# Half as many shared tiles between the steps of the last batch's chain, and their results copied by ScalarE

**Trace summary.** How to read it: one execution, slowest core, us unless ns; L and a number is a source line. 1 busy time by engine, 2 the same in 40 slices (tenths; PEclk the granted TensorE clock), 3 DMA queues, 4 the chain that set the end, 5 groups by cost and what they waited for, 6 DMA issues and landing times. The chain is left out here.

```text
span 1348.4 us, 23394 instructions
## 1 busy us (share of the span) xinstructions
PE 1078.4 (80%) x5315; PEld 616.3 (46%) x5316; DVE 911.1 (68%) x2123; ACT 571.9 (42%) x1467; POOL 780.5 (58%) x768
## 2 busy tenths in 40 slices
PE   5599558998988797787877798799999999999300
PEld 1355212333333333332323365488887888888200
DVE  4456367888989898989883555345555555556497
ACT  1345104666554556555656221144444444444100
POOL 0010004665598888979798765245555565555387
PEclk9899758999999989998979898899999999999755
DMA  6968994582838375656221684486555555554397
GB/s 145 174 242 279 210 111 83 74 127 43 110 93 151 80 160 91 149 103 122 82 86 65 250 340 141 161 290 188 165 170 167 165 167 169 171 164 136 141 424 308
DMA packets 121330, 219.07 MB, mean 162 GB/s; under 512 B 19673, under 2 KB 95024, under 8 KB 119108
## 3 DMA queue, kind: packets, MB, share of 16 engines
q1 hardware_dynamic: 97068, 157.39, 48.6%
q0 software_dynamic: 19968, 56.67, 11.7%
q10 hardware_dynamic: 4224, 4.19, 0.9%
HBM read 126.81 MB, written 95.56 MB: 165 GB/s over the span
## 5 line engine op out<-in xcount | busy, mean ns | idle before, releaser
L675 DVE TENSOR_REDUCE at_nm<-at_s 128x1 f32<-128x512 f32 x512 | 324.2, 682 | 66.1 <-PE at_s L1102 62.5
L1040 POOL TENSOR_TENSOR at_pr<-at_pr,weights 128x436 f32<-128x436 f32 (+1 forms) x256 | 286.8, 1122 | 133.7 <-ACT at_pr L945 129.1
L945 ACT ACTIVATE at_pr<-at_st 128x512 f32<-128x512 f32 x512 | 276.6, 598 | 185.8 <-PE at_st L1116 185.1
L1419 POOL DMA_INDIRECT y<-ex_y,ex_wi x224 | 220.3, 983 | 192.7 <-issue 111.5
L1102 PE MATMUL at_s<-weights 96*128 96x512 bf16 x512 | 209.0, 414 | 47.0 <-DVE at_nm L675 24.7
L1511 PE MATMUL ex_up<-weights,ex_xT 128*128 x896 | 234.9, 385 | 6.3 <-issue 6.1
L1055 POOL DMA_INDIRECT slots<-rt_rows,rt_slots x192 | 191.9, 1000 | 54.7 <-issue 39.3
L1116 PE MATMUL at_st<-weights 111*128 111x512 bf16 x512 | 199.1, 399 | 11.5 <-DVE rt_carry L932 10.8
L1511 PEld LDWEIGHTS ex_up<-weights,ex_xT 128*128 128x128 f32 x896 | 167.4, 191 | 42.1 <-issue 20.8
L1127 PE MATMUL at_o<-at_pr,at_vt 128*32 128x512 f32 x1024 | 145.3, 641 | 35.6 <-POOL at_pr L1040 35.5
L1440 ACT ACTIVATE ex_sg<-ex_up 128x128 f32<-128x128 f32 x224 | 62.1, 277 | 210.4 <-PE ex_up L1511 210.4
(11 more groups left out here) (155 smaller groups left out, 1277.9 us busy)
## 6 DMA issues: line engine op xcount, KB each, us to landing
ex_x<-slots SPq DMA_DIRECT2D x224, 160.0 KB, 2.4
weights<-parts SPq DMA_DIRECT2D x192, 128.0 KB, 7.6
weights<-y SPq DMA_DIRECT2D x8, 2304.0 KB, 20.4
parts<-pr_parts SPq DMA_DIRECT2D x8, 1536.0 KB, 5.7
weights<-in_experts SPq DMA_DIRECT2D x8, 1536.0 KB, 21.7
weights<-y SPq DMA_DIRECT2D x8, 768.0 KB, 22.2
slots<-rt_padrow SPq DMA_DIRECT2D x33, 160.0 KB, 16.5
pr_x<-in_x SPq DMA_DIRECT2D x8, 512.0 KB, 8.0
```

Source lines behind the costliest of these rows:

```text
L675: v.reduce_max(nm[:, j:j + 1], sp_[j % 3][:, :], X, negate=True).then_inc(c["mx"].sem, 1)
L945: s.activation(pr[k % 4][:, j, :], st_[m % 3][:, :], ACT.Exp).then_inc(c["ex"].sem, 1)
L1040: g_.tensor_tensor(pr[k % 4][:, :, lo:hi], pr[k % 4][:, :, lo:hi], near[:, h_:h_ + 2, at:at + hi - lo], ALU.mult).then_inc(c["mul"].sem, 1)
L1419: g.indirect_dma_start(sc["y"], bass.IndirectOffsetOnAxis(ap=wi[u][:, 1:2].bitcast(U32), axis=0), y[u % YR][:, :], None, bounds_check=NY - ...
```

**Starting point.**

| what | before |
| --- | --- |
| median of 3 runs | 1347.76 us (1346.24 to 1352.59) |
| the profiled execution's own time | 1350.22 us |
| its span | 1348.4 us |
| TensorE busy | 1078.4 us (80%) |
| VectorE busy | 911.1 us (68%) |
| ScalarE busy | 571.9 us (42%) |
| GpSimd busy | 780.5 us (58%) |
| mean granted clock of TensorE | 0.911 |

**Computes.**

```python
x = x + attention(layernorm(x), ctx)            # 16 heads, biased softmax, Wo
xf = layernorm(x).reshape(-1, 256)              # 4096 tokens
scores = sigmoid(xf @ gate_weight.T)            # 32 experts in 8 groups
sfc = scores + e_score_correction_bias          # best 4 groups, in them the best 6 experts
tw = scores[topk] / (scores[topk].sum() + 1e-20) * 2.5
routed = sum(tw_e * ((silu(xf @ g_e.T) * (xf @ u_e.T)) @ d_e.T))    # over the 6 chosen
sh = silu(xf @ shared_gate_w.T) * (xf @ shared_up_w.T)
out = x + routed + sh @ shared_down_w.T
```

**Patch.** A table gives the step at which each tile begins: the first ten tiles at steps 0, 2, ..., 18, the others at steps 20 to 41, so the tail has 44 steps and the chain keeps its step numbers. The copy of a tile's down product from PSUM into the accumulator goes from VectorE (`add_shared`, three steps after the tile's begin) to ScalarE (`shared_out`, two steps after it).

```diff
@@ -489,6 +489,8 @@
 
 
 TAIL_O, TAIL_ON, TAIL_COUNT, TAIL_WO, TAIL_STATS, TAIL_XN, TAIL_XT, TAIL_LG = 1, (3, 4), 5, (6, 7), 8, 10, (11, 12), 13
+TAIL_SPARSE = 10
+TAIL_AT = [2 * i if i < TAIL_SPARSE else TAIL_SPARSE + i for i in range(B * TB)]
 TAIL_CHOOSE_ON, TAIL_CHOOSE, TAIL_CHOOSE_STEPS, TAIL_COUNT_LAST = {0: 6, 1: 4, 2: 3, 3: 3}, range(14, 19), 4, 19
 
 
@@ -585,7 +587,11 @@
         block = es.enter_context(nc.Block())
         x_rows = a["x"].rearrange("(b t p) e -> b p t e", b=B, t=TB)
 
-        NTILE = B * TB
+        def tile_at(k):
+
+            return TAIL_AT.index(k) if k in TAIL_AT else None
+
+        TAIL_END = TAIL_AT[-1] + 3
 
         def pad(eng, experts):
 
@@ -734,11 +740,6 @@
                 v.scalar_tensor_tensor(h[u][:, :], sg[u][:, :], 1.0, up[u][:, 0, :], ALU.add, ALU.mult).then_inc(r["h"].sem, 1)
                 v.wait_ge(r["h"].sem, r["h"].value(b, 2 * t + 1))
                 v.scalar_tensor_tensor(h[u][:, :], h[u][:, :], 0.5, up[u][:, 1, :], ALU.mult, ALU.mult).then_inc(r["h"].sem, 1)
-
-            def add_shared(i):
-                b, t = i // TB, i % TB
-                v.wait_ge(r["dn"].sem, r["dn"].value(b, t + 1))
-                v.tensor_copy(acc[:, b, t, :], down[i % 2]).then_inc(r["base"].sem, 1)
 
             def choose(b):
 
@@ -895,7 +896,7 @@
                         divide(n, AT_O.index(k - 1))
 
             def tail():
-                for k in range(NTILE + 3):
+                for k in range(TAIL_END):
                     if k in TAIL_CHOOSE_ON:
                         choosing(B - 2, TAIL_CHOOSE_ON[k])
                     if k == TAIL_O + 1:
@@ -916,10 +917,8 @@
                     if k == TAIL_COUNT_LAST:
                         choosing(B - 1, 4)
                         tables()
-                    if 1 <= k <= NTILE:
-                        gate_hidden(k - 1)
-                    if k >= 3:
-                        add_shared(k - 3)
+                    if tile_at(k - 1) is not None:
+                        gate_hidden(tile_at(k - 1))
 
             for j in range(NH2):
                 row_max(0, j)
@@ -977,6 +976,11 @@
                 b, t, u = i // TB, i % TB, i % 2
                 s.wait_ge(r["up"].sem, r["up"].value(b, t + 1))
                 s.activation(sg[u][:, :], up[u][:, 0, :], ACT.Tanh, scale=0.5).then_inc(r["silu"].sem, 1)
+
+            def shared_out(i):
+                b, t = i // TB, i % TB
+                s.wait_ge(r["dn"].sem, r["dn"].value(b, t + 1))
+                s.copy(acc[:, b, t, :], down[i % 2]).then_inc(r["base"].sem, 1)
 
             def hT_out(i):
                 b, t = i // TB, i % TB
@@ -1010,17 +1014,16 @@
 
             def tail():
                 o_out(B - 1, 3)
-                for k in range(NTILE + 1):
+                for k in range(TAIL_END):
                     if k in TAIL_ON:
                         onT_out(B - 1, TAIL_ON.index(k))
                     if k in TAIL_XT:
                         xT_out(B - 1, TAIL_XT.index(k))
                     if k == TAIL_LG:
                         logits_exp(B - 1)
-                    if k < NTILE:
-                        gate_tanh(k)
-                    if k >= 1:
-                        hT_out(k - 1)
+                    for run, late in ((gate_tanh, 0), (hT_out, 1), (shared_out, 2)):
+                        if tile_at(k - late) is not None:
+                            run(tile_at(k - late))
 
             s.wait_ge(c["v_ones"], 2)
             for g in range(4):
@@ -1287,7 +1290,7 @@
                 values(B - 1, CH // 2 - 1)
                 t.wait_ge(c["ex"].sem, c["ex"].value(B - 1))
                 t.wait_ge(c["mx"].sem, c["mx"].value(B - 1))
-                for k in range(NTILE + 2):
+                for k in range(TAIL_END):
                     if k == TAIL_O:
 
                         o_back(B - 1, 3, lambda: t.wait_ge(c["on"].sem, c["on"].value(B - 1, 3)))
@@ -1307,12 +1310,9 @@
                         logits(B - 1)
                     if k == TAIL_COUNT_LAST:
                         count(B - 1, lambda: t.wait_ge(r["ex"].sem, r["ex"].value(B - 1)))
-                    if k < NTILE:
-                        shared_up(k)
-                    if 1 <= k <= NTILE:
-                        hidden_back(k - 1)
-                    if k >= 2:
-                        shared_down(k - 2)
+                    for run, late in ((shared_up, 0), (hidden_back, 1), (shared_down, 2)):
+                        if tile_at(k - late) is not None:
+                            run(tile_at(k - late))
 
             for j in range(NH2):
                 scores(0, j)
```

**Forecast.** The prediction took TensorE's end to bound the tail: tables 12 us earlier, about 26 us of shared work behind them, an end near 880 instead of 866.5; less the slack, experts about 10 us later, giving 1357 us (1350 to 1364).

**Effect.** The kernel now needs 0.71% more time.

The changed kernel took 1357.76 us in the median of 4 runs (1355.07 to 1362.96), the kernel before 1348.01 us beside it (1346.24 to 1352.59). The ratio is 1.0071 with a 95% interval of 1.0038 to 1.0104: slower by 0.7%, just under 10 us.

The account below looks back on a forecast made before the run.

Parts of the forecast that it names:

- two ends compete: Tail before the experts: pad stores end at 870.1 us, TensorE at 866.5; little more than 3 us can be won.
- The slack: At the old tail's end: TensorE stands about 3.5 us behind the pad stores, subtracted before the experts' later start.
- the tables come 12 us earlier: In the tail's chain: the tables were estimated to be ready 12 us earlier than before.
- about 26 us of shared work moves behind them: On TensorE behind the tables: about 26 us of shared tile work was to be done there.
- 3 us at the count of the second last batch: At that count: a tile's transposes on TensorE wait about 3 us behind VectorE's chain pieces.
- 4 around residual and statistics: Around the residual and the statistics: a tile's transposes wait 4 us behind VectorE's chain pieces.
- 4 to 5 in the choice: In the choice: a tile's transposes wait 4 to 5 us behind VectorE's chain pieces.
- 2 more at the tables: At the tables: the transposes wait some 2 us more, where TensorE already stalled 4.7 us before.
- the sum for TensorE's end, 13.5 us: At the tail's end: TensorE was to end near 880 us instead of 866.5.
- the transposes wait behind VectorE's pieces of the chain: In the thinned steps: TensorE's transposes of a tile wait for VectorE, about 2 to 5 us at each place.
- the experts' start 10 us later: Behind the tail: less the slack of the old end, the experts were to start about 10 us later.
- the copies lie on neither path: Copies moved to ScalarE: each costs VectorE 0.42 us, on neither the pad stores' nor TensorE's path.

**Why the prediction was right, and where its terms were off.**

The main cause: with a shared tile in only every second step of the last batch's chain, TensorE stands idle behind VectorE, and the ten tiles put off are done behind the tables, where they set the end. In the traces TensorE took 122.0 us for the tail instead of 108.7 with the same products, and the kernel took 1357.76 us instead of 1348.01; with the thinning alone it took 1359.78 us, with the copies on ScalarE alone 1348.9 us, and the kernel before beside these two 1349.79 us.

1. The prediction said that two ends compete, pad stores and TensorE, and that with the same products little more than 3 us could be won, as that is what TensorE stands behind the stores. The runs bear it out: the stores came 12 us earlier in the tail and that won nothing, since TensorE ended 21.8 us behind them. The size was off. The 3.5 us are the difference of the two ends, but behind the stores another 2.6 us pass until the first expert load, where behind TensorE's end it is 1.4 us. The slack was 4.76 us (6.16 less 1.40). With five thinned tiles instead of ten it hid 4.8 us of the 7.0 us by which TensorE ended later in the tail, and the kernel took 1.0002 of the time before (0.9987 to 1.0017).

2. It said that the tables come 12 us earlier and about 26 us of shared work moves behind them. The tables' store went out 55.8 us into the tail instead of 67.9, which is 12 us; from there to TensorE's end it took 66.2 us instead of 40.8, which is 25.4 us more.

3. It added TensorE's idle time from pieces: 3 us at the count of the second last batch, 4 around residual and statistics, 4 to 5 in the choice, 2 more at the tables, 13 to 14 in all. This step missed. Measured were 2.7 us at the count, 2.1 (1.57 and 0.52) around residual and statistics, 2.5 in the choice and 1.5 more at the tables, and the whole idle time grew by 9.39 us. That the sum for TensorE's end, 13.5 us, still came near the measured 13.36 is luck: another 3.97 us came from products at a lower clock, a term that the prediction didn't have. How the loss divides between the two differs from trace to trace. With the thinning alone TensorE ended 13.1 us later, of which 11.4 us were idle time and 1.7 us longer products; there the waits in the choice were 4.4 us (2.50 and 1.86), as predicted, and the piece around residual and statistics was 2.1 us again. The Trainium skill, page "Perfetto Trace Analysis", section "Optimization Strategy", names interleaving regimes with different most-contended engines as a way to gain. The runs agree from the other side: with the interleaving half undone, TensorE's idle time in the tail went from 5.83 to 15.22 us.

4. It said that the transposes wait behind VectorE's pieces of the chain. The trace shows it at the count, the residual, the choice and the tables; the 0.52 us behind the statistics were a wait for the tile's own tanh, for which VectorE stood idle too. Moving the transposes one step back cut the waits for gated rows from 14.7 to 3.2 us and the time from 1357.76 to 1350.52 us. These waits hold up everything behind them on TensorE: in the changed kernel the next product, of a tile or of the output projection, came right after the transposes each time. The Trainium skill, page "TensorE: Matmul & The Clock Gate", section "Step-by-step: what each phase is for", says that matmuls stay in program order and only weight loads are pulled ahead; by the order of the matmuls the trace agrees.

5. It put the experts' start 10 us later and the time at 1357 us. The first load went out 8.6 us later in the tail of one trace each (13.36 less the slack of 4.76), and the medians differ by 9.75 us. The direction follows from the mechanism; that the time came within 1 us is in part luck, as the idle time was set too high, the clock left out and the slack set too low.

6. It said that the copies lie on neither path. With the copies alone moved to ScalarE the ratio was 0.9996 (0.9980 to 1.0011).

**What to carry to other kernels.**

Filler work taken out of a dependency chain isn't saved; it is only worth moving where the chain's end is later than the filler's by more than the filler put off, counting for each of the two what still follows before the next stage can begin; a case of that kind wasn't measured here. Before thinning a filled chain, look at the engine that does the filling: where it is busy in every microsecond of the window (here 20.00 us of 20.00 in the middle of the chain), the work taken out of its steps comes back at the end: ten tiles moved cost TensorE 13.36 us, five 7.0. And where an engine works in order, an instruction that waits for another engine's chain should stand behind independent work: one step later for the transposes gave back about 7 us here.

**What the runs showed of the hardware.**

TensorE's clock fell behind a wait in one execution and stayed up behind nearly the same wait in another. With the whole change, the four matmuls of a shared tile's first product took 2.91 us shortly behind the wait of 2.72 us; with the thinning alone they took 1.88 us at the same place, behind a wait of 2.78 us. The granted clock from 777.00 to 781.80 was 0.64 to 0.65 in the first and from 773.49 to 777.40 it was 1.00 in the second:

```profile
776.25 0.44 PE L1211 MATMUL at_st<-ident,at_pr 128*128 128x128 f32 x2 [2.72 <-DVE at_pr L742]
776.52 2.60 PE L1159 MATMUL at_m<-at_wo,at_onT 128*128 128x256 f32 x8
778.91 2.91 PE L1202 MATMUL at_st<-rt_wsh,acc 128*128 128x512 f32 x4
```

```profile
773.49 0.44 PE L1213 MATMUL at_st<-ident,at_pr 128*128 128x128 f32 x2 [2.78 <-DVE at_pr L742]
773.77 1.89 PE L1161 MATMUL at_m<-at_wo,at_onT 128*128 128x256 f32 x8
775.50 1.88 PE L1204 MATMUL at_st<-rt_wsh,acc 128*128 128x512 f32 x4
```

Why the two differ isn't shown. Here the slower products cost 1.7 us (0.71 in the output projection, 2.60 against 1.89 us, and 1.03 in the tile's product), and the next waits gave nothing of it back: they were 1.57 and 0.52 us in the first, 1.56 and 0.52 in the second.

In the choice it was otherwise. With the whole change the clock fell again, to 0.62 from 803.88 to 808.40, behind a wait of 2.45 us, and the products there took 1.7 us more; but then the next transposes found their rows ready. With the thinning alone the clock stayed at 1.00 behind a wait of 2.50 us, and the next transposes waited 1.86 us:

```profile
804.15 2.91 PE L1202 MATMUL at_st<-rt_wsh,acc 128*128 128x512 f32 x4
...
808.44 0.44 PE L1211 MATMUL at_st<-ident,at_pr 128*128 128x128 f32 x2
```

```profile
804.37 0.44 PE L1213 MATMUL at_st<-ident,at_pr 128*128 128x128 f32 x2 [1.86 <-DVE at_pr L742]
```

Over the tail the mean granted clock was 0.93 in the first and 0.96 in the second and the idle time 15.22 and 17.21 us, yet the tail took TensorE 122.03 and 121.79 us. So what a slow clock costs depends on the wait that comes next: it was lost where TensorE's own products were what the chain needed, and hidden where TensorE would have waited for VectorE anyway.
